# Moving the subtraction that makes the low half of y from VectorE to GpSimd

**Profile.** The page is one execution under the profiler, slowest core; times in us unless marked ns, Lnnn a source line. Parts: engine busy times, 40 slices in busy tenths (PEclk is TensorE's granted clock), DMA queues, the critical chain, the costliest instruction groups (busy, mean ns, idle before and its releaser), DMA issues.

```text
span 214.2 us, 3067 instructions
## 1 busy us (share of the span) xinstructions
PE 202.6 (95%) x1142; PEld 98.6 (46%) x1142; DVE 129.1 (60%) x306; ACT 90.1 (42%) x147; POOL 52.4 (24%) x67
## 2 busy tenths in 40 slices
PE   7999999999799999999999999999999937999994
PEld 2349863444344444454444444544444413444443
DVE  3477789989922688877422779877337650073222
ACT  2587786699100256975100337972102281012100
POOL 2192396004540124007410223016203120000000
PEclk9999999999999999999999999999999996999999
DMA  7999132699422132899422042791020048000022
GB/s 176 383 419 386 63 54 49 145 301 146 147 98 98 49 67 40 171 313 114 185 88 108 0 97 42 175 246 34 0 98 2 2 138 159 0 0 0 3 98 98
DMA packets 34623, 25.65 MB, mean 120 GB/s; under 512 B 30384, under 2 KB 30640, under 8 KB 33200
## 3 DMA queue, kind: packets, MB, share of 16 engines
q1 hardware_dynamic: 34608, 25.45, 43.5%
HBM read 13.91 MB, written 4.19 MB: 85 GB/s over the span
## 4 chain that ended last, share of the span: by engine, by line
PE 71%; DVE 14%; ACT 6%; DMA 3%; issue 2%; POOL 1%; SPq 0%; DVEq 0%
PE big L239 23%; PE big L241 22%; PE big L240 22%; DMA wqk<-in_WqkT 2%; DVE x L633 2%; DVE y_hl L645 2%; DVE stats L636 2%; DMA yT<-y_hl 2%; ACT y L475 2%; ACT y_hl L480 1%; DVE hT_lo L682 1%; DVE wup_lo L695 1%; DVE stats L614 1%; ACT x L486 1%; POOL rstd L818 1%
## 5 line engine op out<-in xcount | busy, mean ns | idle before, releaser
L475 ACT ACTIVATE y<-x,shift,rstd 128x512 f32<-128x512 f32 x16 | 13.0, 813 | 65.7 <-POOL shift L820 65.7
L239 PE MATMUL big<-wexp_hi,yT 128*128 128x512 f16 x64 | 24.9, 389 | 5.5 <-DMA yT<-y_hl 5.5
L239 PE MATMUL big<-attnT,xT_hi 128*128 128x512 f16 (+2 forms) x96 | 28.1, 308 | 0.1
L240 PE MATMUL big<-attnT,xT_hi 128*128 128x512 f16 (+2 forms) x96 | 28.1, 308 | 0.0
L241 PE MATMUL big<-attnT,xT_lo 128*128 128x512 f16 (+2 forms) x96 | 28.1, 308 | 0.0
L806 POOL TENSOR_TENSOR xT_lo<-xT_sb,xT_hi 128x1024 f16<-128x1024 f32 x8 | 16.9, 2130 | 43.1 <-ACT xT_hi L436 38.3
L689 DVE SCALAR_TENSOR_TENSOR base<-big,base 128x512 f32<-128x512 f32 (+1 forms) x17 | 11.2, 660 | 25.8 <-PE big L241 25.8
L239 PE MATMUL big<-wdown_hi,hT_hi 128*128 128x512 f16 (+1 forms) x68 | 24.9, 366 | 1.2 <-DVE hT_lo L682 1.2
L241 PE MATMUL big<-wdown_hi,hT_lo 128*128 128x512 f16 (+1 forms) x68 | 24.9, 366 | 0.0
L240 PE MATMUL big<-wdown_lo,hT_hi 128*128 128x512 f16 (+1 forms) x68 | 24.9, 366 | 0.0
L240 PE MATMUL big<-wexp_lo,yT 128*128 128x512 f16 x64 | 24.8, 387 | 0.0
(11 more groups left out here) (104 smaller groups left out, 332.9 us busy)
## 6 DMA issues: line engine op xcount, KB each, us to landing
xT_sb<-in_xT SPq DMA_DIRECT2D x4, 1024.0 KB, 5.1
x_sb<-in_x SPq DMA_DIRECT2D x4, 1024.0 KB, 6.1
out<-base SPq DMA_DIRECT2D x15, 256.0 KB, 2.5
ctx_sb<-in_ctxT SPq DMA_DIRECT2D x4, 512.0 KB, 6.7
wexp<-in_Wexpert SPq DMA_DIRECT2D x1, 1024.0 KB, 11.9
wup<-in_WupT SPq DMA_DIRECT2D x1, 1024.0 KB, 13.0
wdown<-in_WdownT SPq DMA_DIRECT2D x1, 1024.0 KB, 8.3
wqk<-in_WqkT SPq DMA_DIRECT2D x1, 256.0 KB, 4.1
```

The costliest lines, as they stand in the source:

```text
L239: pe.matmul(bank_out, lhs_hi(k), rhs_hi(k), start=(k == 0), stop=False)
L240: pe.matmul(bank_out, lhs_hi(k), rhs_lo(k), start=False, stop=False)
L475: nc.scalar.activation(y[:, t % 2, :], x2[:, t, :], ACT.Identity, bias=shift2[:, b, t:t + 1], scale=rstd2[:, b, t:t + 1]).then_inc(y_ready, 1)
```

**Old kernel.**

| what | value |
|---|---|
| time before, median of 3 runs | 217.82 us (217.15 to 218.34) |
| the profiled execution: its time, its span | 216.09 us, 214.2 us |
| PE (TensorE matmul) busy | 202.6 us, 95% of the span |
| DVE (VectorE) busy | 129.1 us, 60% |
| ACT (ScalarE) busy | 90.1 us, 42% |
| POOL (GpSimd) busy | 52.4 us, 24% |
| mean granted clock of TensorE | 0.992 of full speed |

**Computes.**

```python
def _L0_xattn_ref(teacher_logits, teacher_features, Wq, bq, Wk, bk):
    query = jnp.einsum('bnc,dc->bnd', teacher_features, Wq) + bq
    key = jnp.einsum('bnc,dc->bnd', teacher_features, Wk) + bk
    energy = jnp.einsum('bnd,bmd->bnm', query, key)
    attention = jax.nn.softmax(energy, axis=-1)
    return jnp.einsum('bln,bmn->blm', teacher_logits, attention)

def _L0_ffn_ref(x, W_up, W_down, W_gate, W_expert):
    logits = jnp.einsum('bsd,ed->bse', x, W_gate)
    routing_weights, selected_experts = jax.lax.top_k(logits, 2)
    shared_out = jnp.einsum('bsd,od->bso', jax.nn.relu(jnp.einsum('bsd,od->bso', x, W_up)), W_down)
    rw = jax.nn.softmax(routing_weights, axis=-1)
    expert_out = jnp.einsum('bsd,do->bso', x, W_expert)
    return shared_out + jnp.sum(rw, axis=-1, keepdims=True) * expert_out

x = x + _L0_xattn_ref(_layernorm(x), ctx_1024, Wq, bq, Wk, bk)
x = x + _L0_ffn_ref(_layernorm(x), W_up, W_down, W_gate, W_expert)
```

**Patch.**

`y_low` keeps its operands, its wait and its semaphore, and is issued by GpSimd in place of VectorE. In batch 0 it stands between the low parts of the expert weights and the powers of the second norm; in the later batches `y_low(b, 0)` stands behind `power2(b, 1)`, `y_low(b, 1)` behind `power2(b, 2)`, and the last two behind `power2(b, 3)`.

```diff
         @block.vector
-            def y_low(b, t):
-                dve.wait_ge(y_hi_ready, b * LT + t + 1)
-                nc.vector.tensor_tensor(y_hl[:, t, D:2 * D], y[:, t % 2, :], y_hl[:, t, 0:D],
-                                        ALU.subtract).then_inc(y_split, 1)
...
             residual(0, 0)
             residual(0, 1)
-            y_low(0, 0)
             qk_low(1)
             residual(0, 2)
-            y_low(0, 1)
             for b in range(B):
                 if b >= 1:
                     residual(b, 0)
                     residual(b, 1)
-                    y_low(b, 0)
                     if b + 1 < B:
                         qk_low(b + 1)
-                    y_low(b, 1)
                     residual(b, 2)
                 residual(b, 3)
                 if b + 1 < B:
                     maxima(b + 1, 0)
-                    y_low(b, 2)
                     maxima(b + 1, 1)
                     maxima(b + 1, 2)
-                    y_low(b, 3)
...
                 else:
                     finish(b - 1, 2)
-                    y_low(b, 2)
                     finish(b - 1, 3)
-                    y_low(b, 3)
...
         @block.gpsimd
+            def y_low(b, t):
+                pool.wait_ge(y_hi_ready, b * LT + t + 1)
+                nc.gpsimd.tensor_tensor(y_hl[:, t, D:2 * D], y[:, t % 2, :], y_hl[:, t, 0:D],
+                                        ALU.subtract).then_inc(y_split, 1)
...
             power2(0, 0)
             weight_low(2, wexp_lo[:, 0, :], wexp[:, 0, :], wexp_hi[:, 0, :], wexp_hi_ready, wexp_split)
             power2(0, 1)
+            y_low(0, 0)
             weight_low(2, wexp_lo[:, 1, :], wexp[:, 1, :], wexp_hi[:, 1, :], wexp_hi_ready, wexp_split)
             weight_low(2, wexp_lo[:, 2, :], wexp[:, 2, :], wexp_hi[:, 2, :], wexp_hi_ready, wexp_split)
             weight_low(2, wexp_lo[:, 3, :], wexp[:, 3, :], wexp_hi[:, 3, :], wexp_hi_ready, wexp_split)
+            y_low(0, 1)
             power2(0, 2)
             weight_low(2, wgate_hl[:, :, 1, :], wgate[:], wgate_hl[:, :, 0, :], wgate_hi_ready, wgate_split)
             power2(0, 3)
+            y_low(0, 2)
+            y_low(0, 3)
             for b in range(1, B):
                 xT_low(b)
                 power1(b)
                 if b + 1 < B:
                     ctx_low(b + 1, range(CT))
-                for t in range(LT):
-                    power2(b, t)
+                power2(b, 0)
+                power2(b, 1)
+                y_low(b, 0)
+                power2(b, 2)
+                y_low(b, 1)
+                power2(b, 3)
+                y_low(b, 2)
+                y_low(b, 3)
```

**Predicted.** The prediction took TensorE to bound the kernel. It summed +0.7 us at down(0) and -0.1 us to +0.6 us, giving 218.5 us with a little for tight slacks, range 217.7 to 219.9.

**Outcome.** About level: a run takes 0.43% more time than it did.

| | before | changed |
|---|---|---|
| median of 20 runs each | 217.00 us | 217.91 us |
| range | 216.41 to 218.34 | 217.23 to 219.17 |
| ratio, 95% interval | | 1.0043 (1.0028 to 1.0058) |
| profiled execution: its time, its span | 216.09, 214.2 | 217.89, 215.9 us |
| DVE, POOL busy | 129.1, 52.4 us | 121.1, 66.5 us |

The account below looks back on a forecast made before the run.

Parts of the forecast that it names:

- What bounds the kernel: Whole kernel: TensorE is busy nearly all the time; freeing VectorE pays only where TensorE waits for it, 1.20 us before down(0).
- The queue in front of the third power: Batch 0, GpSimd: two low parts ahead of the third power start that norm about 1.6 us later than 34.28.
- The price of the operation: A subtraction of this size takes 1.13 us on GpSimd against 0.68 on VectorE.
- The landing: Batch 0, third transpose: low part ends near 38.5, so expert(0, 2), begun on landing at 39.76, begins near 41.65, 1.9 us late.
- The slack of 1.2 us: TensorE's 1.20 us wait before down(0) absorbs part of the delay; down(0) starts 0.7 us later, near 58.2.
- No loss in batches 1 and 2, nothing in batch 3: Later batches: no loss in 1 and 2, 0.3 us at worst; batch 3's 4.64 us wait stays, give or take 0.1.
- The way to a larger loss, a fall of TensorE's clock in batch 0: TensorE idles about 1.6 and 1.0 us within 5 us, its clock falls, adding about 1.3 us: 219.8 us; slower: chance 0.27.
- The sum: Whole kernel: +0.7 - 0.1 = +0.6 us, or 218.5 us with a little for the tight slacks.

**Why the prediction was right, and by how much its terms were off.**

**The main cause.** The change loses its time in batch 0 alone, at the third tile of the second norm. GpSimd is already full there; two low parts of 1.15 us now stand ahead of the third power, and the third low part is itself slower. The transpose of the third tile is therefore issued 1.85 us late (38.53 us against 36.68), takes 0.8 us longer to land, and TensorE starts `expert(0, 2)`, the first matmuls that read it, 2.66 us late (42.42 against 39.76). The wait of 1.2 us that TensorE had in front of `down(0)`, the last product of batch 0, absorbs its share, and `down(0)` and all that follows come 1.31 us late (58.78 against 57.47). The kernel lost 0.9 us in the medians, and 1.1 to 1.3 us where runs of the same mean clock are compared. With the four low parts of batch 0 back on VectorE, and the other twelve still on GpSimd, the loss was gone (ratio 1.000); with batch 0 alone on GpSimd it was all there (1.007).

**What bounds the kernel: right.** The prediction held that time taken off VectorE pays only where TensorE waits for VectorE. VectorE is busy 8.0 us less (121.1 against 129.1), and nothing came of it: its chain in batch 0 even ended 0.4 us later than before. Both times it started the low half of the down weights at 47.2 us, after a wait for ScalarE, and in the changed kernel its last operation waited 0.24 us for ScalarE, which had waited 1.99 us for TensorE.

**The queue in front of the third power: right.** The norm was to start about 1.6 us late; it was 1.53 (35.81 against 34.28). The power itself took 0.56 us in place of 1.00, the contention that was to go away. The low part was to end near 38.5, and ended at 38.50. The Trainium skill, "SBUF — State Buffer", section "Who interferes with whom", says that a VectorE instruction with two inputs in SBUF contends with a GpSimd instruction that reads SBUF. The traces agree: before, the third power took 1.00 us beside VectorE's subtraction (32.47 to 33.46 us) and the first two took 0.54 without it; after, one `wup_lo` on VectorE took 1.65 us in place of 0.68 beside the fourth low part on GpSimd.

```profile
32.88 1.00 POOL L818 TENSOR_TENSOR rstd<-var,minus_half 128x1 f32<-128x1 f32 x1
```

The delay of `wup_lo` was not foreseen, and cost nothing: VectorE was through with all four at the old time, 42.4 us.

**The price of the operation: right.** 1.15 us against 0.68, a factor of 1.7. The Trainium skill, "GPSIMD Engine Reference", section "4.1 Engine selection", puts an elementwise operation with two inputs at about twice VectorE's time; the trace has somewhat less.

**The landing: the term that was mis-sized.** The step "expert(0, 2) begins near 41.65, 1.9 us late" took 3.1 us from issue to use, as before. It was 3.89: `expert(0, 2)` began at 42.42, and `down(0)` was 1.3 us late in place of 0.7. A fetch of instructions, one packet on another DMA queue, falls into this transpose, 2.25 us behind its issue. Over the 96 transposes of batches 0 to 2 in eight traces, the 24 with a fetch beginning 0.6 to 2.4 us behind their issue landed in 3.15 to 4.12 us, the other 72 in 3.02 to 3.16. When the third low part alone was made on VectorE, in a place where VectorE was idle anyway, its transpose was issued 0.56 us earlier, the fetch began 2.46 us behind its issue, it landed in 3.10 us, and the whole loss was won back (216.94 us, ratio 1.0004). That the fetch is what delays the landing rests on this coincidence; no run moved the fetch alone, and why it comes when it does stays open.

**The slack of 1.2 us: right.** With the first two low parts back on VectorE and the gap of TensorE filled with idle matmuls, `expert(0, 2)` was 1.54 us late and `down(0)` only 0.18 us, ratio 1.0014. With the third low part alone back on VectorE it was 1.36 us late and `down(0)` not at all. The slack was thus a little over the 1.2 us of the prediction, and the delay of 2.66 us went beyond it by 1.31.

**No loss in batches 1 and 2, nothing in batch 3: right.** TensorE has no wait for a transpose in batches 1 and 2 of the changed kernel; in batch 3 it waits 4.74 us against 4.64. With the low parts of batches 1 to 3 alone on GpSimd the ratio was 1.0000 (0.9978 to 1.0022).

**The way to a larger loss, a fall of TensorE's clock in batch 0: not met, but near.** In the profiled execution of the changed kernel TensorE waits 1.41 and 1.65 us and stays at 2.4 GHz. With the first two low parts of batch 0 on VectorE it has one long wait, 1.96 us, and the profiled execution fell to 1.2 GHz behind it. Three of its twelve runs, this one among them, had a mean clock of 0.976 and took 219.4 us, where its runs at 0.984 took 217.4. With five matmuls put into the wait none of twelve did, which can be chance; `down(0)` started at 57.65 us with them and at 59.44 in the execution that fell. So a fall here costs 1.8 to 2.0 us, and the prediction's price of 1.3 us was too low.

**The sum, and some luck.** The predicted 218.5 us stood on 217.8 us for the kernel before, so it said +0.7 us; measured are +0.9 in the medians, and 1.1 to 1.3 at equal clock, up to nearly twice the forecast. The difference is the landing of the transpose. The kernel before turned out at 217.0 us, 0.8 below the figure of three runs that the prediction started from, and this hid the missing part: the measured 217.91 us lies 0.2 us above the lower end of the range, though the loss was larger than forecast.

**What to carry to other kernels.**

Moving work to an engine with idle time helps or hurts by where it stands in that engine's order: look at the stretch in which the engine has no gap, and at who waits for what stands behind the moved work, not at its busy share (24% here). A delay on the way to the bounding engine is paid as the sum of all delays less the slack at the next wait, so two changes that are nearly free one by one can cost together. One operation moved back won all of it, partly because the transpose behind it then landed in 3.10 us in place of 3.85. When an operation is put on an in-order engine at a moment at which its input is not there yet, all behind it waits too. With the last two low parts in their old place on VectorE, that engine stood for 2.08 us, and its last operation for `down(0)` came about 1.1 us late; the kernel took 219.06 us, more than with all of them on GpSimd, though in the execution that was traced a longer wait of TensorE and a fall of its clock, not VectorE, set the time.

**What the hardware showed that was not expected.**

In batches 0 to 2 a transposing DMA of a 128x1024 float16 tile landed in 3.02 to 3.16 us, and in 3.15 to 4.12 us when a fetch of instructions began 0.6 to 2.4 us behind its issue; beside fetches that began earlier, or 2.46 us or more behind the issue, it took at most 3.14 us. TensorE's clock fell to 1.2 GHz behind single waits of 1.96 and 2.06 us in batch 0, in two profiled executions, and by the mean clocks not in every execution of the same kernels. In the profiled execution of the changed kernel it did not fall behind waits of 1.41 and 1.65 us that followed each other, and none of that kernel's 20 runs had a mean clock below 0.984. At 1.2 GHz matmuls of 512 columns followed each other after 0.43 us in place of 0.22.
